# Mixture-of-experts layer on one core: two scatters in flight, eight staged weight chunks, list tables and one held sum at another place

**Profiler page.** How to read it: one execution, slowest core, us unless ns; L and a number is a source line. 1 busy time by engine, 2 the same in 40 slices (tenths; PEclk the granted TensorE clock), 3 DMA queues, 4 the chain that set the end, 5 groups by cost and what they waited for, 6 DMA issues and landing times. The chain is left out here.

```text
span 1291.8 us, 25674 instructions
## 1 busy us (share of the span) xinstructions
PE 1187.5 (92%) x8506; PEld 829.6 (64%) x8506; DVE 666.3 (52%) x1325; ACT 507.7 (39%) x915; POOL 642.5 (50%) x764
## 2 busy tenths in 40 slices
PE   1579999999999999999988878999999889898996
PEld 1467777777777777777766765666655555555642
DVE  6778767767676776777767642232222222221102
ACT  5576435445344444445434432333332323232210
POOL 7888565464574473564554532444333433433320
PEclk9999999999999999999999988999999989999998
DMA  8261222122131222221222126999887687787738
GB/s 240 73 212 49 68 56 61 49 57 57 57 71 44 56 65 57 57 49 58 64 75 56 51 54 152 172 171 162 155 147 157 137 156 146 148 153 124 125 50 308
DMA packets 176622, 135.57 MB, mean 105 GB/s; under 512 B 117789, under 2 KB 141365, under 8 KB 176416
## 3 DMA queue, kind: packets, MB, share of 16 engines
q1 hardware_dynamic: 157664, 97.02, 31.1%
q0 software_dynamic: 18048, 37.47, 16.3%
q10 hardware_dynamic: 832, 0.02, 0.0%
HBM read 69.83 MB, written 44.45 MB: 88 GB/s over the span
## 5 line engine op out<-in xcount | busy, mean ns | idle before, releaser
L960 PE MATMUL PU<-xT,wreg 128*128 128x256 f16 x4224 | 504.4, 274 | 9.7 <-DVE srng L1239 9.7
L960 PEld LDWEIGHTS PU<-xT,wreg 128*128 128x128 f16 x4224 | 412.4, 98 | 81.3 <-DVE srng L1239 6.8
L698 POOL DMA_INDIRECT moe_d<-wkv,acc x71 | 114.6, 1615 | 265.7 <-issue 178.5
L1065 PE MATMUL PU<-acc,wkv 128*128 x1284 | 222.0, 320 | 4.2 <-DMA wkv<-xT 4.2
L992 PE MATMUL PD<-wreg,hreg 128*128 128x512 f16 x858 | 206.7, 379 | 0.0
L1065 PEld LDWEIGHTS PU<-acc,wkv 128*128 128x128 f16 x1284 | 127.9, 100 | 78.0 <-issue 4.7
L779 ACT ACTIVATE srng<-PU 128x256 f32<-128x256 f32 x176 | 67.0, 381 | 253.8 <-PE PU L960 250.1
L598 POOL TENSOR_TENSOR hreg<-srng,hreg 128x256 f16<-128x256 f32 x165 | 122.1, 743 | 71.3 <-ACT hreg L795 69.9
L1086 PE MATMUL PD<-acc,wkv 128*128 (+1 forms) x639 | 149.7, 379 | 1.5 <-DVE wkv L1450 1.5
L992 PEld LDWEIGHTS PD<-wreg,hreg 128*128 128x128 f16 x858 | 84.1, 98 | 73.8 <-issue 0.4
L1450 DVE TENSOR_TENSOR wkv<-PR,wkv 128x384 f16<-128x384 f32 x71 | 39.6, 557 | 169.6 <-ACT wkv L858 142.9
(11 more groups left out here) (174 smaller groups left out, 1360.2 us busy)
## 6 DMA issues: line engine op xcount, KB each, us to landing
wreg<-in_L_ffn_w_up_gate SPq DMA_DIRECT2D x48, 176.0 KB
acc<-in_x SPq DMA_DIRECT2D x32, 256.0 KB, 3.0
wkv<-in_ctx SPq DMA_DIRECT2D x32, 256.0 KB, 2.8
xhl_d<-wkv SPq DMA_DIRECT2D x32, 256.0 KB, 2.3
moe_d<-acc SPq DMA_DIRECT2D x13, 512.0 KB, 4.2
out<-moe_d SPq DMA_DIRECT2D x2, 3328.0 KB, 21.1
acc<-n_L_ffn_shared_w_up_gate SPq DMA_DIRECT2D x16, 256.0 KB, 5.9
wreg<-in_L_ffn_w_down SPq DMA_DIRECT2D x12, 256.0 KB
```

The lines of the kernel that those rows point to most:

```text
L698: pool.indirect_dma_start(out=moe_d, out_offset=bass.IndirectOffsetOnAxis(ap=didx[:, t:t + 1], axis=0), in_=ostage[t % 3], in_offset=None, ...
L960: mm = pe.matmul(PU[r][:, gu * UN:(gu + 1) * UN], sU[:, m, gu, a, kt, :], xT[:, u.par, b, kt, :], start=(kt == 0 and a + b == 0), stop=(kt ...
L1065: mm = pe.matmul(up_set[t % 2][gu][:, 0:I], xgT[:, t % 4, a, kt, :], weights(h, ((gu * 2 + b) * KT + kt) * I, P, I), start=(kt == 0 and a ...
```

**Starting point.**

| what | before |
|---|---|
| median of three runs | 1293.77 us (1287.72 to 1302.0) |
| profiled execution | 1293.49 us |
| its span | 1291.8 us |
| TensorE busy (PE) | 1187.5 us (92%) |
| VectorE (DVE), ScalarE (ACT), GpSimd (POOL) busy | 666.3, 507.7, 642.5 us |
| mean granted clock | 0.982 |

**Reference program.**

```python
# x, ctx: (16, 256, 512) f32; D = 512, J = 1408, E = 8 experts, K = 2, I = 352
x = x + tanh(g_xattn) * wkv(time_decay, time_first, layernorm(x), ctx)   # a scan over 256 steps
f = layernorm(x).reshape(4096, 512)
shared = (silu(f @ Wg) * (f @ Wu)) @ Wd                                  # J = 1408
top, sel = top_k(f @ router, 2); cw = softmax(top)
# each (token, choice) takes the next free slot of its expert, capacity 1280; the rest is dropped
routed[tok] += cw * ((silu(f[tok] @ Ug[e]) * (f[tok] @ Uu[e])) @ Dn[e])  # for each slot of expert e
x = x + tanh(g_ffn) * (routed + shared)
```

**Patch.** Two scatters may be in flight, on two semaphores in turn. GpSimd reads from a table how many scatters must have landed: the one two back, and at the first tile of an expert the one before as well. DRAM rows for empty lanes alternate between two blocks. Staging buffers go from four to eight, chunks are asked for four tiles ahead instead of two, and the chunks of expert 0 are spread over units 12 to 14. GpSimd makes the list tables in unit 13 instead of after unit 14. The first held unit's sum is added before its part from DRAM is back, and so need not wait for it.

```diff
-    return 2 + n % 4, 16 * (n // 4 + 1)
+    return 2 + n % STAGED, 16 * (n // STAGED + 1)     # STAGED = 8
...
@@ SyncE @@
-                elif w >= EARLY * WCH + 4:
-                    sp.wait_ge(ew_lo, w - 3)
+                elif w >= EARLY * WCH + STAGED:
+                    sp.wait_ge(ew_lo, w - STAGED + 1)
...
-            for t in range(2):
+            for t in range(LOAD_AHEAD):               # LOAD_AHEAD = 4
                 for e, q in chunks_at(t):
                     load_chunk(e, q)
             for t in range(NPOS):
                 if t + 4 < NPOS:
                     turn_slots(t + 4)
-                for e, q in chunks_at(t + 2):
+                for e, q in chunks_at(t + LOAD_AHEAD):
                     load_chunk(e, q)
-            sp.wait_ge(rows_added, 16 * NPOS)
+            for r in range(2):
+                sp.wait_ge(rows_added[r], 16 * ((NPOS + 1 - r) // 2))
...
             for c in range(FIRST_HELD * UT, TILES):
+                sp.wait_ge(combined, HTILES)
                 sp.wait_ge(down_added, c + 1)
@@ GpSimd @@
+                    if key(u, s) == (13, 4):
+                        expert_tables()
+                    if key(u, s) == (13, 5):
+                        place_tables()
+                    if key(u, s) == (13, 7):
+                        home_tables()
...
-            place_tables()
             for r in LAST:
                 for t in range(UT):
                     send_slots(r, t)
...
+            pool.wait_ge(drains_ready, 1)
             for t in range(NPOS):
+                if t >= 3:
+                    n = pool.value_load(drains[0:1, t:t + 1], min_val=16, max_val=16 * NPOS)
+                    wait_alone(rows_added[(t - 1) % 2], n)
+                elif t > 0:
+                    wait_alone(rows_added[(t - 1) % 2], 16 * (1 + (t - 1) // 2))
+                if t >= 2:
+                    wait_alone(rows_added[t % 2], 16 * (t // 2))
                 pool.wait_ge(ostaged, t + 1)
-                if t > 0:
-                    wait_alone(rows_added, 16 * t)
                 pool.indirect_dma_start(
                     out=moe_d, out_offset=bass.IndirectOffsetOnAxis(ap=didx[:, t:t + 1], axis=0),
-                    in_=ostage[t % 3], in_offset=None, compute_op=ALU.add).then_inc(rows_added, 16)
+                    in_=ostage[t % 3], in_offset=None, compute_op=ALU.add).then_inc(rows_added[t % 2], 16)
@@ ScalarE @@
                 if t >= 3:
-                    act.wait_ge(rows_added, 16 * (t - 2))
+                    act.wait_ge(rows_added[(t - 3) % 2], 16 * (1 + (t - 3) // 2))
@@ TensorE @@
-                pe.wait_ge(psteps, PSTEPS + 1)
+                pe.wait_ge(psteps, PSTEPS + 4)
                 pe.matmul(PR[:, 0:NPOS], tokt[:, :, 0], Pm, start=True, stop=False)
-                pe.matmul(PR[:, 0:NPOS], lane, spare, start=False, stop=True).then_inc(slots_turned, 1)
+                pe.matmul(PR[:, 0:NPOS], lane, spare, start=False, stop=False)
+                pe.matmul(PR[:, 0:NPOS], ones, spare_at, start=False, stop=True).then_inc(slots_turned, 1)
@@ VectorE @@
+            def place_drains():
+                pstep(9, dve.tensor_tensor(begins, places[0:1].unsqueeze(2).to_broadcast([1, NPOS, E]),
+                                           counts[0:1, 1 + E:1 + 2 * E].unsqueeze(1).to_broadcast([1, NPOS, E]), ALU.is_equal))
+                pstep(10, dve.tensor_reduce(begin, begins, AX.X, ALU.max))
+                dve.scalar_tensor_tensor(out=drains, in0=begin, scalar=16.0, in1=landed[:, 1:1 + NPOS],
+                                         op0=ALU.mult, op1=ALU.add).then_inc(drains_ready, 1)
...
             for t in range(NPOS + 1):
+                if t == 2:
+                    add_down(FIRST_HELD * UT, 0, (PT, PR))
...
+            add_down(FIRST_HELD * UT + 1, 1, (PT, PR))
+            wait_alone(down_added, FIRST_HELD * UT + 2)
             dve.wait_ge(sums_in, 16)
...
-            for c in range(FIRST_HELD * UT, TILES):
+            for c in range(FIRST_HELD * UT + 2, TILES):
                 add_down(c, c % UT, (PD, (PT, PR))[c // UT % 2])
```

More of the change, by code:

```diff
@@ L32 @@
 TRASH = E * CAP
+WCH = 2 * KT + IT
 NPOS = NTOK * TOPK // P + E - 1
@@ L35 @@
 HOMES = 3
+STAGED = 8
+LOAD_AHEAD = 4
 EARLY = 2
-EARLY_UNIT = 13
+EARLY_SLOTS = [(v, m) for v in (12, 13, 14) for m in (0, 5, 7, 10)][:WCH]
+EARLY_AT = {slot: q for q, slot in enumerate(EARLY_SLOTS)}
+EARLY_LOAD_AT = {((v, m + 1) if m + 1 < JT else (v + 1, 0)): q + 2 for q, (v, m) in enumerate(EARLY_SLOTS) if q + 2 < WCH}
 SMALL = 9728
-WCH = 2 * KT + IT
 TABS = 6
@@ L42 @@
 PMADE = 10
-CMADE = 10 + E - 1 + 2 * E
+CMADE = 6 + 6 + 4 + E - 1
 HELD = 3
@@ L146, in build @@
         xhl_d = nc.dram_tensor("xhl_d", (NTOK, 2 * D), F16, kind="Internal").ap()
-        moe_d = nc.dram_tensor("moe_d", (NTOK + 2 * P, D), F32, kind="Internal").ap()
+        moe_d = nc.dram_tensor("moe_d", (NTOK + 4 * P, D), F32, kind="Internal").ap()
         slot_d = nc.dram_tensor("slot_d", (TRASH + TOPK * NTOK, 2), F32, kind="Internal").ap()
@@ L202, in build @@
         homes = carve(NPOS).bitcast(mybir.dt.int32)[0:1, :]
+        drains = carve(NPOS).bitcast(mybir.dt.int32)[0:1, :]
         assert at[0] <= 7700
@@ L230, in build @@
         one = small(1)
-        no_home = small(NPOS, 1)
+        assert START[1:] == [ET * e - ET + 1 for e in range(1, E)]
+        home_row = small(HOMES * HOMES * ET, 1)
+        no_home = home_row[:, ET - 1:ET - 1 + NPOS]
+        landed = small(NPOS + 1, 1)
+        spare_rows = small(NPOS + 1, 1)
         spare = small(NPOS, 1)
+        spare_at = small(NPOS, 1)
         lane = small(P, 1)
+        ones = small(P, 1)
+        begins = small(NPOS * E, 1).rearrange("p (t e) -> p t e", e=E)
+        begin = small(NPOS, 1)
         filled = small(E * ET).rearrange("p (e j) -> p e j", e=E)
@@ L242, in build @@
         sUw = wreg[:, 0:JT * 2048].bitcast(F32)
-        wst += [sUw[:, D * r:D * (r + 1)] for r in range(4)]
-        sums = sUw[:, 4 * D:(4 + HTILES) * D].rearrange("p (j c) -> p j c", j=HTILES)
+        wst += [sUw[:, D * r:D * (r + 1)] for r in range(STAGED)]
+        sums = sUw[:, STAGED * D:(STAGED + HTILES) * D].rearrange("p (j c) -> p j c", j=HTILES)
         tab_rows = srng[0:2 * KT, 1, 0:P]
@@ L314, in build @@
         cmade = sem("cmade"); counts_ready = sem("counts_ready"); psteps = sem("psteps")
-        homes_turned = sem("homes_turned"); homes_ready = sem("homes_ready")
+        homes_turned = sem("homes_turned"); homes_ready = sem("homes_ready"); drains_ready = sem("drains_ready")
         gathered = [sem(f"gathered{r}") for r in range(4)]
@@ L331, in chunks_at @@
             return [(n + EARLY, q) for q in range(WCH) if (q // 2 if q < 6 else q - 3) == m]
-        ew_in = [sem(f"ew_in{r}") for r in range(6)]
+        ew_in = [sem(f"ew_in{r}") for r in range(2 + STAGED)]
         ew_hi = sem("ew_hi"); ew_lo = sem("ew_lo")
@@ L337, in build @@
         eh_turned = sem("eh_turned"); edown_ready = sem("edown_ready"); ostaged = sem("ostaged")
-        rows_added = sem("rows_added"); moe_started = sem("moe_started")
+        rows_added = [sem(f"rows_added{r}") for r in range(2)]; moe_started = sem("moe_started")
         sums_in = sem("sums_in")
@@ L351, in build @@
         MOE_PARTS = FIRST_HELD + 1
-        EARLY_PARTS = 12
+        EARLY_PARTS = 11
         up_set = [(PU[0], PU[1]), (PU[2], PL)]
@@ L415, in load_chunk, with unit @@
                     sp.dma_start(wst[r][0:IM[j], :], w_dn[e, j * P:j * P + IM[j], :]).then_inc(ew_in[r], 16)
-            def unit(u, first=0, also=None):
+            def unit(u, first=0):
                 for s in range(first, JT):
@@ L433, in unit @@
                             load_x(v.shift(2), k)
-                    if also is not None:
-                        also(s)
+                    if key(u, s) in EARLY_LOAD_AT:
+                        load_chunk(0, EARLY_LOAD_AT[key(u, s)])
                     for j in D_LOAD_AT.get(key(u, s), ()):
@@ L439, in unit @@
                         sp.wait_ge(pmade, PMADE)
-                        sp.dma_start(moe_d[NTOK - HTILES * P:NTOK + 2 * P, :].rearrange("(p a) (b c) -> p (a b) c", p=P, c=P),
-                                     zeros[:, :].unsqueeze(1).to_broadcast([P, (HTILES + 2) * KT, P])).then_inc(moe_started, 16)
+                        sp.dma_start(moe_d[NTOK - HTILES * P:NTOK + 4 * P, :].rearrange("(p a) (b c) -> p (a b) c", p=P, c=P),
+                                     zeros[:, :].unsqueeze(1).to_broadcast([P, (HTILES + 4) * KT, P])).then_inc(moe_started, 16)
             for k in range(UT):
@@ L457, in _ @@
             for v in range(2 * LOOP[1], UNITS - 1):
-                if v == EARLY_UNIT:
+                if v == EARLY_SLOTS[0][0]:
                     sp.wait_ge(moe_started, 16 * EARLY_PARTS)
-                unit(Unit(0, v), 0, (lambda q: load_chunk(0, q)) if v == EARLY_UNIT else None)
+                    for q in range(2):
+                        load_chunk(0, q)
```

(44 more changed lines are left out.)

**Predicted.** TensorE was taken to set the pace, with its idle time and the lower clock after it to win. 5 - 0.5 + 24 + 10.9 = 39.4 us off 1293.8 gave about 1254 us, between 1242 and 1272 us.

**After the run.** Run time went down by 3.4%.

| | before | after |
|---|---|---|
| median | 1291.59 us (4 runs, 1287.72 to 1302.0) | 1249.88 us (4 runs, 1245.9 to 1252.33) |
| ratio | | 0.9662, 95% interval 0.9598 to 0.9725 |
| profiled execution's own time and its span | 1293.49 and 1291.8 us | 1249.73 and 1248.0 us |
| TensorE, VectorE, ScalarE, GpSimd busy | 1187.5, 666.3, 507.7, 642.5 us | 1176.1, 668.4, 508.3, 650.1 us |
| mean granted clock | 0.982 | 0.990 |

A run over 1.5% above the fastest of its kernel counts as slow; of all the runs told here three do, all of the kernel with one scatter in flight and the new loads (1297.5 to 1313.9 us beside its 1271.1 us).

The account below looks back on a forecast made before the run.

Parts of the forecast that it names:

- Expert tiles: 71 expert tiles: loads issued two tiles earlier and two scatters in flight win 24 us of the 30.5 us excess.
- The DMA engines are busy 0.7 to 0.9 of the time: Expert tiles: the reason given for counting only 24 us of the 30.5 us excess as won.
- Tail: After the expert tiles: adding the first held unit early removes TensorE's 8.57 us stand and slower matmuls behind it, 10.9 us.
- Dense part: Last unit of the dense part: list tables made two units earlier win 5 us, small list steps cost about 0.5 us.
- the term of 5 us: Dense part, list sends: tables made two units earlier take 5 us off TensorE's 6.49 us stand behind VectorE.
- The three added list steps: Dense part, at the list: three more small steps cost about 0.5 us.
- The other side, 1336 us by crowded queues: Expert tiles: chunk bursts and overlapping scatters delay gathers and transposes, 0.8 us more a tile, 1336 us; slower by over 1%: 2%.

**Why the time was forecast well and its largest cause was not.**

The change cut the median from 1291.59 to 1249.88 us, a ratio of 0.9662 (0.9598 to 0.9725). **The main cause is the second scatter in flight.** With it alone among the changes to scatters and loads (four staging buffers, two tiles of lead as before) the kernel took 1246.3 us, and the 71 expert tiles 408.6 us from the first to the last instead of 440.0. With the new loads but one scatter in flight four runs took 1271.1 to 1313.9 us, and the tiles 447.9 us in the profiled one (1302.8 us).

- *Expert tiles: 24 us forecast from an excess of 30.5; measured 31.4.* The size was near, the cause was not, so its nearness is luck: the change held both remedies, and the one put second did the whole work. The prediction took ScalarE's 56.1 us of waiting for weight chunks as the reason and put the earlier loads first, scatters second. This step failed: the chunk was the last link of a chain. A single scatter took 6.75 us from its start to the start of the next while a tile needs 5.85, so the gather behind it in GpSimd's program came late, SyncE stood 199.5 us for gathered rows with the next chunk behind them in its order, and only then did ScalarE and TensorE wait. SyncE's waits for a free staging buffer, 4.9 us in all, could have told it beforehand.
- *"The DMA engines are busy 0.7 to 0.9 of the time", hence 6 us held back.* They were busy 0.93 to 0.96 through most of the expert stretch after the change, and TensorE lost nothing. This step failed too: the busy share limited nothing here, since each transfer landed before it was needed.
- *Tail: 10.9 us forecast, 11.0 measured, with the wrong reason, and near by luck.* The prediction gave it to the early add of the first held unit. With that add put back to its late place the kernel took 1245.0 us and its tail 43.0 us, no more than with it. And with the early add but one scatter in flight the profiled tail took 55.0 us, as long as the 54.1 us before. The tail was shortened by the scatters, which no longer ran 17 us behind the tiles.
- *Dense part: 4.5 us forecast.* The profiled pair shows 1.4 us. The stall at the list sends shrank by 4.2 us (6.49 to 2.27), and with the tables put back late it was 8.62 us and the kernel took 1253.1 us, 7 to 8 us above the kernels measured beside it and 3 us above the changed one: the term of 5 us was about right. The three added list steps, forecast at 0.5 us, go with a wait of 2.36 us. TensorE also stood longer for transposed rows in front of the router's matmuls, 5.3 us from 700 us on against 1.7 before, and 3.6 to 6.5 us in three of the other kernels with the change; why is open. In all, its waits from 700 us to tile 0 were 17.1 us before and 17.3 us after. The stretch also varies: tile 0 came at 790.0, 792.3 and 796.35 us in three kernels with early tables.
- *The other side, 1336 us by crowded queues,* did not come: from the fourth to the 70th, the scatters started 5.8 to 6.0 us behind the transposes of their tile, and they landed in 4.9 us at the median instead of 5.5.

Why a single scatter could not hold the pace is shown only in part. Once the chain is behind, each scatter is issued 0.8 us after the last has landed, so the landing sets the turn: 5.9 us at the median from 880 to 1150 us before, 5.0 us from 880 to 1115 us after. With 64 of the 71 gathers left out, and still one scatter in flight, its turn was 5.95 us, the tiles took 408.6 us and the kernel 1255.4 us. With the weight chunks cut by about 10 of 13 MB instead, the turn stayed at 6.42 us and the kernel took 1277.2 us. So without the gathers nearly all of the excess goes, without the chunks some of it.

But a gather issued behind the scatter is not the reason by itself: after the change one stands 1.9 us behind each scatter too and needs 4.5 us to land, so that the next scatter is issued while it is under way, and still lands in 5.0 us. The Trainium skill, DMA: Bandwidth & Descriptors, section "Two DMAs through the same engine are not ordered", says that descriptors of one queue start in order on an engine but overlap, and this trace agrees. What the slow landings have in common is another thing: in the kernel before, 30 of 41 scatters began together with the transposes of rows that had come late, and landed in 6.12 us; the other 11 took 5.11 us, and after the change none of 41 began so. That would close a loop: a late scatter makes late transposes, and these meet the next scatter. Leaving out the gathers broke that loop as well, and no run separates it from the gathers' own 16.8 MB. It is the likelier reason, not a shown one. How the first turns slipped at 880 us is open too.

The same page of the Trainium skill, in "Rules for kernel authors", says that an accumulating DMA must wait for an earlier one that touches the same bytes. That is why the change still drains at each new expert. From the fourth scatter on no turn after the change was longer than 6.04 us, against 5.85 us of a tile, so the drains were nearly free. No run here tries to leave them out.

**What to carry to other kernels.**

Before enlarging a buffer whose loads come late, ask what the issuing queue waited for: if it stood for something else in its program, more buffers and an earlier request don't help. Here they left the kernel at 1271.1 to 1313.9 us when taken without the second scatter, and they changed nothing beside it. A serial chain of round trips needs room below the pace of the engine it feeds. The last five turns before, when gathers and chunk loads had ended, took 5.4 to 5.7 us against 5.85 us a tile, and that was no room. Of the 43.8 us between the two profiled executions, 42.4 lie in the tiles and the tail, which the second scatter carried. Measure each part of a bundled change alone; three of four parts looked useful in the trace, and one carried the expert stretch and the tail.

**What the runs showed of the hardware.**

- An indirect scatter-add of 128 rows of 2 KB holds GpSimd for 1.58 us and lands 4.6 to 7.5 us after its issue (median 5.5) when chained, 4.6 to 5.9 us (median 4.9) with two allowed in flight. By the fit in the Trainium skill, DMA: Bandwidth & Descriptors, section "Anatomy of one DMA", 256 KB would take an estimated 2.6 us; the measured 4.6 us and more decide here.
- The same scatter-add landed in 6.12 us at the median when a DMA transpose was issued within 0.5 us before to 1.5 us after it, and in 5.11 us otherwise (30 and 11 scatters of the kernel before). With a gather behind each but no transpose beside it, it landed in 4.99 us after the change (median of the 21 of those 41 scatters whose landing is on record).
- The lateness builds up slowly: after the first turn of 6.45 us twelve of about 5.85 us, then turns of 6.75 us on average. TensorE waits first 70 us after the first slip, since gathers are issued seven tiles ahead. The first wait is not where the fault begins.
- TensorE's idle time from tile 0 to tile 70 was 20.3 us before (440.0 us, 419.7 busy), the excess 30.5 us. The rest goes with a lower granted clock, 0.94 to 0.97 over four windows of 58 or 59 us from 974 us on, against 1.00 in every window after.
